# A gather behind a stack, and maxima over nine attention steps

## The diff under test

Gather 1 of batch 1 now also waits for the first stack of batch 0. The pairs made beside batch 0's groups stand in nine steps instead of eight, in parts of 3, 3, 2, and their turn of maxima a step later. Block 3's hats move from ahead of the attention into group 0's steps 1 to 4, and some finishes, hats and turns of blocks move by a step or two.

```diff
-HATS_AT = {4: (0, 5), 5: (0, 10), 6: (1, 3), 7: (1, 8)}
-FINISH_AT = {2: (0, 2), 3: (0, 7), 4: (1, 0), 5: (1, 5), 6: (1, 10), 7: (2, 3)}
-TURN_AT = [(0, 0), (0, 1), (0, 3), (0, 8), (1, 1), (1, 6), (1, 11), (2, 4)]
+HATS_AT = {3: (0, 1), 4: (0, 5), 5: (0, 10), 6: (1, 2), 7: (1, 7)}
+FINISH_AT = {2: (0, 3), 3: (0, 8), 4: (1, 0), 5: (1, 5), 6: (1, 10), 7: (2, 2)}
+TURN_AT = [(0, 0), (0, 1), (0, 5), (0, 10), (1, 2), (1, 7), (1, 11), (2, 4)]
...
+SPREAD = [0, 3, 6, 8, 11, 14, 16, 19, 22, 24]
...
-                    if n <= NG and s in LATE_PAIRS:
+                    if n < NG and s < len(SPREAD) - 1:
+                        at[s] += [("pair", p, n + 1) for p in ALL_PAIRS[SPREAD[s]:SPREAD[s + 1]]]
+                    elif n == NG and s in LATE_PAIRS:
                         at[s] += [("pair", p, n + 1) for p in ALL_PAIRS[3 * s:3 * s + 3]]
...
-                    at[TURN_STEP].append(("turn_max", 0, n + 1))
+                    at[TURN_STEP + (n < NG)].append(("turn_max", 0, n + 1))
...
                 if k == 1:
+                    pool.wait_ge(stack_in[0], STACK_IN)
                     pool.wait_ge(warp_mixed, SB + 2)
...
                 if k == 1:
+                    pool_hold(stack_in[0], STACK_IN)
                     pool_hold(warp_mixed, SB + 2)
...
-            for k in (2, 3):
-                for part in range(4):
-                    hat(k, part)
+            for part in range(4):
+                hat(2, part)
             act.wait_ge(late_mixed, 2)
```

## What the kernel has to compute

```python
def layer(x):
    warped = rigid_transform(x, shift, angle)          # bilinear, 4 taps per point
    Q, K, V = (heads(warped @ W + b) for W, b in qkv)
    scores = where(causal, Q @ K.T / 4, -1e5)
    x = x + sum_over_heads(softmax(scores) @ V @ WO + bO)
    y = zX * lap_x(x) + zY * lap_y(x) + zR * x * (1 - x)
    w = softmax over the two largest of (y @ W_router + b_router)
    return x + sum(w[e] * (relu(y @ W1[e] + b1[e]) @ W2[e] + b2[e]) for e in range(8))
```

## The kernel as it stood

| what | before |
|---|---|
| median time (3 runs) | 1030.47 us (1028.92 to 1031.17) |
| profiled execution: time, span | 1029.85 us, 1028.0 us |
| TensorE busy, mean granted clock | 737.8 us (72%), 0.87 |
| VectorE, ScalarE, GpSimd busy | 520.1, 360.5, 285.7 us |
| transfers | 151.00 MB, mean 147 GB/s |
| 190 to 210 us: DMA share, TensorE, VectorE busy | 0.93, 20.00, 17.31 us |
| 210 to 220 us: DMA share, TensorE, VectorE busy | 1.02, 0.32, 6.39 us |
| 300 to 320 us: TensorE, VectorE, ScalarE, GpSimd busy | 16.46, 14.98, 15.15, 12.77 us |

### One profiled run, no edit

The page is one execution under the profiler, slowest core; times in us unless marked ns, Lnnn a source line. Parts: engine busy times, 40 slices in busy tenths (PEclk is TensorE's granted clock), DMA queues, the critical chain, the costliest instruction groups (busy, mean ns, idle before and its releaser), DMA issues.

```text
span 1028.0 us, 14095 instructions
## 1 busy us (share of the span) xinstructions
PE 737.8 (72%) x4027; PEld 439.9 (43%) x4028; DVE 520.1 (51%) x1039; ACT 360.5 (35%) x912; POOL 285.7 (28%) x268
## 2 busy tenths in 40 slices
PE   0340222745868889889999958509999999999992
PEld 0340111332323324433454415405677667766672
DVE  6173555768868665667778604712332323233330
ACT  0122343262556634363655543002222232223220
POOL 0113444853766413001100052050211121111211
PEclk9865555777989999999999976759999999999997
DMA  8688797797843017979402245531222112121223
GB/s 260 196 284 307 264 317 253 280 309 203 252 164 104 2 62 215 323 249 351 170 3 83 94 154 168 187 142 26 31 36 36 31 31 36 31 36 31 32 31 92
DMA packets 95523, 151.00 MB, mean 147 GB/s; under 512 B 9365, under 2 KB 69322, under 8 KB 95306
## 3 DMA queue, kind: packets, MB, share of 16 engines
q1 hardware_dynamic: 74136, 85.76, 27.2%
q0 software_dynamic: 16784, 61.51, 19.8%
q10 hardware_dynamic: 4546, 3.08, 1.0%
HBM read 95.86 MB, written 56.37 MB: 148 GB/s over the span
## 4 chain that ended last, share of the span: by engine, by line
PE 48%; DVE 7%; issue 3%; ACT 2%; DMA 1%; another core or an unknown queue 1%; SPq 0%; POOLq 0%; POOL 0%; ACTq 0%; DVEq 0%
PE psum L1432 13%; PE psum L1416 13%; PE psum L1357 4%; PE psum L1424 3%; PE psum L1187 3%; PE psum L1371 3%; DVE arena L1647 3%; PE psum L1320 2%; ACT arena L1113 1%; PE psum L1309 1%; PE psum L1408 1%; DMA arena<-qk_rows 1%; PE psum L1200 1%; PE psum L1376 1%
## 5 line engine op out<-in xcount | busy, mean ns | idle before, releaser
L1113 ACT ACTIVATE arena<-psum 128x512 f32<-128x512 f32 (+3 forms) x384 | 170.9, 492 | 149.1 <-PE psum L1376 102.2
L1647 DVE TENSOR_REDUCE arena<-psum 128x2 f32<-128x1024 f32 (+2 forms) x192 | 176.0, 954 | 55.9 <-PE psum L1193 42.9
L1168 ACT ACTIVATE arena<-psum,b_cols 128x128 f32<-128x128 f32 x312 | 84.7, 382 | 262.7 <-PE psum L1424 262.7
L1432 PE MATMUL psum<-arena 128*128 x624 | 142.8, 382 | 3.1 <-ACT arena L1168 3.1
L1416 PE MATMUL psum<-arena 128*128 x312 | 142.5, 600 | 0.8 <-DVE arena L1937 0.7
L983 POOL DMA_INDIRECT results<-arena,home x39 | 60.7, 1556 | 269.5 <-DVE arena L1956 205.0
L1187 PE MATMUL psum<-arena 96*128 96x512 bf16 (+3 forms) x384 | 107.5, 346 | 35.9 <-DVE arena L1647 19.5
L1371 PE MATMUL psum<-arena 99*128 99x512 bf16 (+3 forms) x384 | 117.1, 343 | 22.3 <-ACT arena L1113 16.9
L1432 PEld LDWEIGHTS psum<-arena 128*128 128x128 f32 x624 | 116.8, 192 | 18.3 <-issue 3.8
L1945 DVE COPY arena<-psum 128x1024 f32<-128x1024 f32 x39 | 47.8, 1225 | 101.9 <-PE psum L1416 101.9
L1357 PE MATMUL psum<-arena 128*32 128x512 f32 (+3 forms) x768 | 87.8, 531 | 0.5 <-ACT arena L1113 0.5
(11 more groups left out here) (206 smaller groups left out, 970.9 us busy)
## 6 DMA issues: line engine op xcount, KB each, us to landing
pairs_x<-zeros SPq DMA_DIRECT2D x4, 4160.0 KB, 25.9
arena<-L_ffn_W SPq DMA_DIRECT2D x16, 1024.0 KB
arena<-qk_rows SPq DMA_DIRECT2D x16, 768.0 KB, 10.2
table<-arena SPq DMA_DIRECT2D x20, 384.0 KB
qk_rows<-arena SPq DMA_DIRECT2D x16, 384.0 KB, 6.1
arena<-pairs_x SPq DMA_DIRECT2D x39, 130.0 KB, 2.1
qk_rows<-arena SPq DMA_DIRECT2D x16, 256.0 KB, 6.3
padded<-arena SPq DMA_DIRECT2D x2, 1328.0 KB
```

The costliest lines, as they stand in the source:

```text
L1113: nc.scalar.activation(probs[at % 2][h][:, q0:512], banks[turn % SCORE_BANKS][:, q0:512], ACT.Exp, scale=DH ** -0.5).then_inc(exp_done, 1)
L1168: ins = nc.scalar.activation(hidden_t[:, f], banks[3 + f // 4][:, (f % 4) * P:(f % 4 + 1) * P], ACT.Relu, bias=b1_cols[:, bass.ds(e, 1), f])
L1432: ins = t_.matmul(banks[5][:, 0:D], hidden_t[:, f], w2_all[:, bass.ds(e, 1), f].squeeze(1), start=f == 0, stop=f == FC - 1)
L1647: return v.reduce_max(part[:, 2 * pair:2 * pair + 2, qb], psum[:, first:first + 2, 0:keys], AX_X)
```

## Expected

It took GpSimd and VectorE in turn to set the time before the first maximum, and TensorE's waits for maxima to be reducible in the groups; +8 - 1.5 - 5 + 2 = +3.5 us gave 1034 us, 8 times in 10 between 1024 and 1042.

## Timing with the edit

The edit cost 0.91% of the run time.

The changed kernel took 1039.19 us (median of 12 runs, 1031.42 to 1046.93) beside 1029.58 us for the kernel before (12 runs, 1025.16 to 1033.06). The ratio is 1.0091, 95% interval 1.0065 to 1.0117: slower by about 9.4 us. The slowest of the twelve runs, 1046.93 us, fell in a slower state of the chip and is left out of the ratio, so the medians above differ by a little more.

The account below looks back on a forecast made before the run.

Parts of the forecast that it names:

- the spread: First four attention groups: 24 pairs over nine steps cut TensorE's 19 us of waits by about a third, gaining some 5 us.
- the later turn: Attention groups: the turn at step 9 leaves stored maxima less time to land before the next group, costing about 2 us.
- The wait for the stack: Before the first maximum: stack 7 us earlier, but block 0's sums and finish follow the wait, so the maximum loses 8 us.
- block 3's hats: Ahead of the attention: taking them out of ScalarE's stream before the first exponential returns about 1.5 us.

## Looking back

### Why the direction was right and the size too small

**What the time is lost to.** The forecast was 3.5 us slower. The change costs 9.4 us, and the larger part, 6 us, comes from the turn of maxima that was put at step 9 of a group: with the turn back at step 8 and all else as changed, the kernel took 1034.71 us, a ratio of 1.0032 to the kernel before instead of 1.0091. The turn is not slow itself. SyncE works through its queue in order, and in it the store of group 3's turned maxima stands ahead of the load of the second batch's first stack. With the turn a step later the load was issued 10.8 us after VectorE's part of the fourth projection instead of 6.5 us, and TensorE, whose first pairs of that stack stand at step 0 of the next group, waited 3.43 us. With only these two entries exchanged, the turn still at step 9, the load was at 6.5 us again, the wait was gone and the kernel took 1032.76 us beside 1026.96 us for the kernel before in the same session (1.0045): by the ratios, 4.7 of the 6 us came back. That exchange is what shows the cause; the rest is within the intervals. The other 3.3 us (1.0032) are what the wait and the spread leave together.

**The stop costs more than its length.** In windows of the kernel after (window, length, busy time with the instructions of TensorE, its weight loads, VectorE, ScalarE and GpSimd, then granted clock, DMA share, GB/s):

```profile
404.00:407.00 3.00, 3.00 (x19) 1.14 (x19) 0.75 (x1) 1.95 (x6) 1.64 (x2) 1.00 1.09 251
407.00:411.00 4.00, 0.57 (x5) 0.27 (x4) 0.75 (x1) 1.18 (x3) 1.90 (x3) 0.92 1.07 292
411.00:417.00 6.00, 6.00 (x29) 3.51 (x28) 1.55 (x3) 2.28 (x4) 0.00 (x0) 0.50 1.09 383
```

and of the kernel with the two entries exchanged:

```profile
404.00:407.00 3.00, 3.00 (x19) 1.49 (x18) 2.28 (x5) 1.39 (x4) 1.76 (x2) 1.00 1.08 230
407.00:411.00 4.00, 4.00 (x29) 1.68 (x31) 1.56 (x3) 2.95 (x9) 1.77 (x2) 1.00 1.08 335
411.00:417.00 6.00, 6.00 (x47) 4.46 (x44) 2.98 (x6) 2.47 (x7) 1.76 (x2) 1.00 1.08 343
```

TensorE is busy for all of 411 to 417 us in both, but after the wait the granted clock was 0.50 (1.2 GHz), without it 1.00 (2.4 GHz), and it did 29 instructions instead of 47. The same eight products with the values (L1362, 128x256) took 1.08 us in the one and 0.64 us in the other. From the load's issue to VectorE's last instruction on group 4's turned maxima went 55.0 us with the turn at step 9 and 51.4 us with the entries exchanged. The Trainium skill (TensorE: Matmul & The Clock Gate, HAM oscillation) says that a TensorE which waits for transfers between its bursts falls back to the half rate; this trace agrees, with 0.50 after 3.43 us of waiting.

**The term that failed most.** The forecast priced the later turn at about 2 us, for the time in which the stored maxima must land before the next group. That was the wrong consumer: from 250 to 500 us in the changed kernel TensorE waited for stored maxima once, 4.8 us ahead of the first group, as in the kernel before. The price is 6 us, paid by the load queued behind the store.

**The wait for the stack: right in the start, not in its net.** The forecast was that the first maximum moves from 225 to 233 us, 8 us later, since the sums and the finish of the second batch's first block (block 0) stand behind the wait, though the stack comes sooner. It put about 16 us of work between the stack and the maximum, and 16.0 us were measured; the stack came 9.2 us sooner instead of 7, so the maximum moved by 6.1 us (both against gather 0, the first gather of the second batch). The wait alone, put into the kernel before, cost 0.77% (1037.97 us), 7.9 us. In the new order of steps it costs 0.35 to 0.36%, 3.7 us. Each of these differences has an interval of about 0.3% to either side. With the sums of block 0 put ahead of the wait the first maximum was 10 us sooner and the time still 1039.75 us, as TensorE then waited 9.48 us for the stored maxima of group 0 instead of 4.78 us, with the held-back gathers moving beside them. So the wait's price is not these sums alone; how it divides between them and the later traffic stays open.

**The spread: a second term that failed.** Forecast was a gain of 5 us in the groups, about a third of TensorE's waits for the maxima and the negated maxima, and 1.5 us from block 3's hats. Of the two waits the first fell from 10.3 to 5.5 us and the second grew from 8.8 to 12.7 us: together 19.1 to 18.2 us, a gain of 0.9 us. With the turn at step 8 the sum was 19.8 us. The second wait is for two small instructions of VectorE (128x32), which took 0.19 and 0.18 us where GpSimd was idle and up to 4.83 us where GpSimd's sums ran; in the new order they meet these sums in two groups instead of one. Taken without the wait and with the turn at step 8, the new order is worth nothing (0.9997, interval 0.9974 to 1.0020). Beside the wait it measured 0.45% (4.6 us) faster than the old order (1.0032 against 1.0077). The traces point the same way: the store of the last group's maxima was issued 391.7 us behind gather 0 before, 392.3 us in the new order without the wait, 398.4 us with the wait alone and 394.0 us with both (the turn at step 8). But the difference between these two results is about as large as its interval, and why the new order should pay only beside the wait was not traced.

**The sum.** Forecast: +8 - 6.5 + 2 = 3.5 us. Measured, taking the wait first, then the new order, then the turn: +7.9 - 4.6 + 6.1 = 9.4 us. This split depends on the order in which the parts are put in: with the new order first it is -0.3 for the order, +3.6 for the wait and +6.1 for the turn. So it is partly luck that the first two terms look right; in both splits the turn measured three times its forecast. The time fell inside the stated range, but most of the loss came by a path that the forecast did not have.

### What to carry to other kernels

Before a producer is moved by one step, look for everything that stands behind its store in the issuing engine's queue, not only for who reads what is stored: here three stores of 8 KB held a stack load that it had nothing to do with. Before work is spread to shorten a wait, look at what ends the wait: here the second of two waits ended with two small instructions that are slow beside GpSimd's sums, and spreading did not help those. A wait put into an in-order stream delays all that follows in it, and the transfers it holds back still have to move later, beside something else. On a TensorE that runs at full clock, price a stop of a few us at its length and the slow stretch after it.

### What the runs showed of the hardware

Unexpected was how much VectorE gained from GpSimd's silence. VectorE's conversion of 128x512 f32 to bf16 while GpSimd did the sums of block 0, in the changed kernel with these sums moved ahead of the wait:

```profile
194.87 2.04 DVE L1641 CAST arena<-arena 128x512 bf16<-128x512 f32 x1
...
199.06 2.03 DVE L1641 CAST arena<-arena 128x512 bf16<-128x512 f32 x1
```

```profile
198.55 2.25 POOL L917 TENSOR_TENSOR arena<-arena,x 128x768 f32<-128x768 f32 x1
```

and in the kernel after, where GpSimd stood at the wait:

```profile
192.37 0.42 DVE L1641 CAST arena<-arena 128x512 bf16<-128x512 f32 x1
...
194.09 0.42 DVE L1641 CAST arena<-arena 128x512 bf16<-128x512 f32 x1
```

The same conversion took 2.04 and 0.42 us; the slow one at 199.06 us ended 0.29 us behind GpSimd's instruction beside it. In the changed kernel the first stack's load was issued 26.3 us after gather 0, against 33.1 us before. With the sums ahead of the wait, so that only the gathers are held back, it was 31.3 us. So 5.0 of these 6.8 us come from holding the sums, beside which VectorE's projection parts are slow, and only 1.8 us from holding the gathers. With the gathers held, in either run, the load then took about 9 us from its issue to the first user instead of 11.3 us. The Trainium skill (SBUF — State Buffer, Who interferes with whom) says that VectorE's conversions in their fast mode and GpSimd's work in memory keep each other out of a shared port; the two durations agree with that.
